# Two normalisations moved from VectorE to ScalarE, and the row counters of a routed token tower computed another way

## The chip, the cores and the metric

One core of a Trainium2 chip runs the whole program. The metric is the device time of one execution in microseconds (us), the median of several executions; lower is better.

## The reference, cut to what matters

```python
# x: 64 sequences of 256 token ids, D = 256
h = _L0_tok_ref(x, ...)     # embedding + one-head attention + residual + LayerNorm (gamma, beta)
h = h + _L0_attn_ref(_layernorm(h), ...)    # 16 heads of 16, ALiBi, causal
h = h + _L0_ffn_ref(_layernorm(h), ...)     # each token goes to the one expert of 32 with the largest logit

def _layernorm(x, axis=-1, eps=1e-05):
    m = jnp.mean(x, axis=axis, keepdims=True)
    v = jnp.var(x, axis=axis, keepdims=True)
    return (x - m) / jnp.sqrt(v + eps)
...
    logits = x_flat @ router_w.T + router_b
    routed_idx = jnp.argmax(logits, axis=-1)
    y_all = jax.vmap(expert_mlp)(weights1, bias1, weights2, bias2)
    out_flat = y_all[routed_idx, jnp.arange(n)]
```

There are three normalisations: the first belongs to the token layer, the second stands ahead of the 16-head attention, the third ahead of the router and the experts.

## The kernel before, in words

The program has two stages. In the first, 64 sequences go one after the other through attention and routing; a sequence is two tiles of 128 tokens by 256 channels, in float32. In the second, 160 blocks of 128 rows (one expert each) are read back from a table of rows in memory, put through their expert and scattered to the output. The change touches the first stage alone.

The first stage is a software pipeline written out by hand. The work of a sequence is cut into some 75 named steps. `PLACES` gives each step a place on each engine that takes part in it, counted in heads (16 heads make one iteration). `plan` sorts the steps of one engine by their place modulo 16, and `run_iterations` emits them in that order for every iteration, each for the sequence that the whole part of the place names: a place of -12 on VectorE means 12 heads ahead of that sequence's first head. So one iteration holds the 16 heads of sequence n, the token layer of n+2 and n+3, the normalisation and projections of n+1, the output and router of n-1, and the row counting of n-2 and n-3. A place sets only the order on its own engine; all else is held together by semaphores. Every engine works strictly in order, so a step that waits holds up all that is behind it on that engine.

The steps that the text speaks of:

- `scores`, `weights`, `turn`, `evacuate`, `mix` (once for each head; `mix` once for four): PE makes the scores of a head (L1209, L1210); VectorE adds the ALiBi bias and takes the maximum (L876); ScalarE takes the exponential and the row sums (L684); PE transposes it (L1217); VectorE copies it out of PSUM for even heads (L887), ScalarE for odd ones (L694); PE multiplies by the values (L1233). PE may be at most two heads ahead of VectorE, since there are two buffers of scores.
- `norm1`, `norm2`, `norm3` (VectorE, `normalize`, L822): (x - mean) * rstd, two instructions of 128x256 each, into `xhat`, `xn`, `xf`. Ahead of each stand `stats` (L810) and `aggregate` (L816) on VectorE, and `rstd_of` (L528, L530) on GpSimd. The mean and rstd of the third are kept in two columns of the row buffer `h2`.
- `affine` (L537, L542) and `residual` (L548), GpSimd: h1 = xhat * gamma + beta, and h1 plus a bias.
- `norm_turn`, `router_turn`: PE transposes `xn` or `xf` (L1120), ScalarE copies the result (L651, L706). `project_q`, `project_k`, `project_v` (L1126, L1133) follow; the queries and keys are split in three bfloat16 parts by ScalarE (L664), VectorE (L863) and GpSimd (`split_q`, `split_k`, L555, L557), and SyncE stacks the parts by DMA (L449). `scores` of the sequence waits for all of them.
- `gather` (L510), `embed` (L519, L523), GpSimd: the rows of the embedding, by two indirect DMAs, and two additions.
- `take_mix` (ScalarE, L700), `scale_mix` (VectorE, L900), `out2` (PE, L1133), `hidden_rows` (VectorE, L907): the output of the attention.
- `rank` (PE, L1264 to L1269): for each token and expert the next free row of the expert (`row_at`, added by a float32 product of one row of ones with `row_at`, L1264) plus the number of earlier tokens of this sequence that chose the expert (bfloat16 products of `tri` and `ones` with the one-hot choice). `take_rank` (VectorE, L964) copies the three counts out.
- `over`, `fresh`, `fresh_two`, `beyond`, `diagonal`, `spread` (VectorE, L971 to L1006): how many new blocks each expert needs. `before` (PE, L1274): a float32 product of `ones_f` with `spread`, which gives the number of the first new block. `gap`, `jump`, `position`, `pick_rank`, `sum_rank`, `place` (VectorE), `next_limit` and `place` (GpSimd; the latter scatters the rows by L595) follow.

```python
            def normalize(i, dst, src, s):
                mean, scale = moments(i, s)
                for t in range(TT):
                    last = v.tensor_scalar(dst[:, t, :], src[:, t, 0:D], mean[:, t, 0:1], scale[:, t:t + 1], ALU.subtract, ALU.mult)
                return last
```

Of the kernel before, what the change touches and what calls it, by code (L numbers as in the profile page):

```python
# [39 lines left out]
    "embed": dict(Pool=-40.59),  # L40
    "embed_turn": dict(ACT=-37.02, PE=-37.38),
    "tok_qk": dict(ACT=-35.35, PE=-35.88, DVE=-34.19),
    "tok_v": dict(PE=-32.2, DVE=-31.6),
    "tok_scores": dict(PE=-34.08),
    "tok_softmax": dict(DVE=-33.39, ACT=-33.74),
    "tok_turn": dict(ACT=-31.28, PE=-31.43, DVE=-28.2),
    "tok_mix": dict(PE=-29.56, DVE=-28.34),
    "tok_out": dict(PE=-27.76, DVE=-26.57),
    "stats1": dict(DVE=-25.61),
    "aggregate1": dict(DVE=-23.32),  # L50
    "rstd1": dict(Pool=-19.1),
    "norm1": dict(DVE=-19.45),
    "affine": dict(Pool=-14.18),
    "residual": dict(Pool=-8.33),
    "stats2": dict(DVE=-15.49),
    "aggregate2": dict(DVE=-14.35),
    "rstd2": dict(Pool=-12.77),
# [1 line left out]
    "norm_turn": dict(PE=-11.67, ACT=-11.33),
    "project_q": dict(ACT=-9.17, PE=-9.61, DVE=-8.12),  # L60
    "project_k": dict(PE=-8.82, ACT=-8.62, DVE=-5.24),
    "project_v": dict(ACT=-7.65, PE=-7.18),
    "split_q": dict(Pool=-3.43),
    "split_k": dict(Pool=1.12),
    "stack": dict(SP=14.84),
    "scores": dict(PE=0.32),
    "weights": dict(ACT=1.23, DVE=1.14),
    "turn": dict(PE=2.9),
    "evacuate": dict(ACT=2.56, DVE=3.17),
    "mix": dict(PE=7.65),  # L70
    "recip": dict(DVE=18.5, Pool=21.94),
    "take_mix": dict(ACT=19.12),
    "recip_turn": dict(PE=19.69),
    "scale_mix": dict(DVE=20.62),
    "out2": dict(PE=21.55),
    "hidden_rows": dict(DVE=22.38),
    "stats3": dict(DVE=22.89),
# [15 lines left out]
    "fresh": dict(DVE=39.76),
    "fresh_two": dict(DVE=39.92),
    "beyond": dict(DVE=40.86),
    "diagonal": dict(DVE=40.98),
    "spread": dict(DVE=41.13),
    "before": dict(PE=41.78),
    "gap": dict(DVE=41.77),
    "jump": dict(DVE=43.45),  # L100
    "carry": dict(DVE=46.0),
    "position": dict(DVE=43.78),
    "next_row": dict(DVE=46.61),
    "next_limit": dict(Pool=59.28),
    "pick_rank": dict(DVE=43.89),
    "sum_rank": dict(DVE=46.21),
    "place": dict(DVE=46.41, Pool=50.68),
# [1255 lines left out]
```

## Time and profile before

| what | value |
|---|---|
| median of 3 executions | 2214.63 us (2214.46 to 2215.59) |
| the profiled execution's own time | 2213.21 us |
| its span, first to last instruction | 2211.5 us |
| PE / PE weight load | 2062.9 us (93%) / 1652.3 us (75%) |
| VectorE (DVE) | 2002.2 us (91%) |
| ScalarE (ACT) | 1691.8 us (77%) |
| GpSimd (POOL) | 1359.1 us (61%) |
| mean granted TensorE clock | 0.985 |

The busy times are a mean over unlike stages: a start, the 64 sequences, the end of the routing and the 160 expert blocks. PE's matmuls are pipelined, so that its records overlap and a busy PE can still be waiting; what it can do is read from the distance between the starts of its rows.

### The profile page before, as it was taken

Reading aid. Unit: us, or ns where it says so; the run is one execution under the profiler, and the core shown is the slowest. Engines: PE = TensorE matmul, PEld = TensorE weight load, DVE = VectorE, ACT = ScalarE, POOL = GpSimd, SP = SyncE. Lnnn points to the kernel's source line nnn. Section 1 sums busy time; section 2 is a strip of 40 time slices with the busy share of each in tenths; the row PEclk is TensorE's granted clock in tenths of the full one; section 3 lists DMA queues with packets and bytes.
Section 4 is the critical chain, followed back from the end, with each engine's and each line's share of the span. In section 5 each row is a group of like instructions: output and inputs, shape, how many; then the busy total and the mean of one; then the engine's idle time right before and its main releaser. Section 6 shows DMA issues by size and latency. Waiting matters only on the chain.

```text
span 2211.5 us, 62676 instructions
## 1 busy us (share of the span) xinstructions
PE 2062.9 (93%) x16710; PEld 1652.3 (75%) x16710; DVE 2002.2 (91%) x8424; ACT 1691.8 (77%) x6113; POOL 1359.1 (61%) x1849
## 2 busy tenths in 40 slices
PE   4899999999999999999999999999999999839997
PEld 3687777777777777777777877777777777627775
DVE  3699999999999999999999999999999999945664
ACT  1688888888888888888888888888888888816775
POOL 4556666666666666666666666666666665426776
PEclk9999999999999999999999999999999999969999
DMA  8555544444544444444545444455554443424674
GB/s 211 78 83 88 85 81 81 78 79 81 88 88 85 80 81 78 79 81 88 88 88 83 77 80 79 79 88 88 88 79 82 75 71 65 69 56 138 206 212 143
DMA packets 195740, 206.02 MB, mean 93 GB/s; under 512 B 36663, under 2 KB 183102, under 8 KB 195393
## 3 DMA queue, kind: packets, MB, share of 16 engines
q1 hardware_dynamic: 175426, 151.11, 39.5%
q0 software_dynamic: 19968, 50.90, 9.0%
q8 instruction: 143, 2.34, 0.5%
q14 instruction: 203, 1.66, 0.4%
...
## 4 chain that ended last, share of the span: by engine, by line
PE 60%; DVE 19%; issue 11%; ACT 4%; POOL 3%; DMA 2%; SPq 0%; DVEq 0%; POOLq 0%; ACTq 0%
PE ps_t L1217 12%; PE ps_b L1126 12%; PE ps_y L1233 9%; PE ps_a L1133 8%; DVE sc L876 4%; ACT pr L684 3%; PE ps_b L1160 3%; PE ps_s L1210 3%; PE ps_c L1120 3%; POOL out_dram L606 3%; DVE onehot L954 3%; PE ps_a L1175 2%; DVE h L804 2%; DVE xhat L822 2%; PE ps_s L1209 2%
## 5 line engine op out<-in xcount | busy, mean ns | idle before, releaser
L684 ACT ACTIVATE pr<-sc,nmax 128x128 f32<-128x128 f32 (+1 forms) x2048 | 908.3, 447 | 125.5 <-DVE nmax L876 117.0
L876 DVE CUSTOM_DVE_ANT_0 sc<-ps_s,alibi 128x128 f32<-128x128 f32 (+1 forms) x2048 | 642.0, 349 | 13.3 <-PE ps_s L1210 5.6
L1217 PE MATMUL ps_t<-ident,pr 128*128 128x128 f32 x3072 | 523.7, 279 | 7.1 <-ACT pr L684 3.9
L1217 PEld LDWEIGHTS ps_t<-ident,pr 128*128 128x128 f32 x3072 | 357.5, 143 | 75.4 <-issue 25.6
L684 ACT ACTIVATION_READ_ACCUMULATOR pr<-sc,nmax 128x1 f32 x2048 | 392.2, 192 | 0.0
L694 ACT ACTIVATE w_room<-ps_t 128x384 f32<-128x384 f32 x512 | 247.5, 483 | 97.4 <-PE ps_t L1217 97.4
L887 DVE COPY w_room<-ps_t 128x384 f32<-128x384 f32 x512 | 282.7, 552 | 9.0 <-PE ps_t L1217 4.3
L1210 PE MATMUL ps_s<-kst,qst 96*128 96x256 bf16 x1024 | 277.5, 271 | 0.0
L1209 PE MATMUL ps_s<-kst,qst 96*128 96x128 bf16 x1024 | 227.0, 222 | 8.2 <-DMA kst<-part 5.7
L523 POOL TENSOR_TENSOR xb<-x,tok_bias 128x512 f32<-128x512 f32 x64 | 81.5, 1273 | 236.6 <-DVE h L804 236.5
L1233 PE MATMUL ps_y<-w_room,vpad 128*32 128x256 f32 (+1 forms) x4096 | 220.2, 333 | 0.7 <-ACT w_room L694 0.7
L595 POOL DMA_INDIRECT rows_dram<-h,place_i x128 | 130.7, 1021 | 75.0 <-POOL h L590 53.6
L1233 PEld LDWEIGHTS ps_y<-w_room,vpad 128*32 128x32 f32 x4096 | 107.1, 109 | 85.3 <-issue 41.5
L876 DVE DVE_READ_ACCUMULATOR2_ANT nmax<- 128x1 f32 x2048 | 164.9, 81 | 0.4
L510 POOL DMA_INDIRECT x<-in_tok_emb_dram,ids x128 | 133.2, 1041 | 40.5 <-issue 30.2
L557 POOL TENSOR_TENSOR part<-rest,part 128x512 bf16<-128x512 f32 x128 | 149.8, 1170 | 10.7
L537 POOL TENSOR_TENSOR xg<-xhat,gamma 128x512 f32<-128x512 f32 x64 | 81.5, 1273 | 100.2 <-DVE xhat L822 100.2
L810 DVE BATCH_NORM_STATS2 bn<-h 128x6 f32<-128x256 f32 x384 | 142.0, 410 | 0.8 <-POOL h L542 0.6
L1210 PEld LDWEIGHTS ps_s<-kst,qst 96*128 96x128 bf16 x1024 | 101.6, 99 | 38.1
L1126 PE MATMUL ps_a<-xnT,wq 128*128 128x256 f32 x512 | 121.2, 379 | 1.6 <-DVE h L804 0.9
L1133 PE MATMUL ps_c<-wo,ynT 128*128 128x256 f32 x512 | 121.3, 379 | 0.9 <-DVE ynT L900 0.9
L1133 PE MATMUL ps_a<-wv,xnT 128*128 128x256 f32 x512 | 121.1, 379 | 0.2 <-DVE rest L863 0.2
...
## 6 DMA issues: line engine op xcount, KB each, us to landing
qst<-part SPq DMA_DIRECT2D x384, 128.0 KB
kst<-part SPq DMA_DIRECT2D x384, 128.0 KB
alibi<-rows_dram SPq DMA_DIRECT2D x160, 132.0 KB, 2.6
...
x<-in_tok_emb_dram,ids POOLq DMA_INDIRECT x128, 5.6
rows_dram<-h,place_i POOLq DMA_INDIRECT x128, 2.5
...
```

What stands on the lines that cost most here:

```text
L557: g.tensor_tensor(part[i][:, 2, :, :], rest[i][:], part[i][:, 1, :, :], ALU.subtract).then_inc(part3_ready, 1)
L684: last = s_.activation(pr[h % 2][:, c0:c1], sc[h % 2][:, c0:c1], ACT.Exp, bias=nmax[:, h % 2, t:t + 1], scale=-1.0, accum_out=sums[s.par][ ...
L694: s_.activation(prT[h % (2 * QUADS)], ps_t[1][:, 0:3 * P], ACT.Copy).then_inc(prT_odd, 1)
L810: last = v.bn_stats(bn[i][:, t, :], src[:, t, 0:D])
L876: last = v.tensor_tensor_reduce(out=sc[h % 2][:, c0:c1], in0=ps_s[h % 2][:, c0:c1], in1=alibi[:, head_of(h), c0:c1], scale=-(DH ** -0.5), ...
L887: v.tensor_copy(prT[h % (2 * QUADS)], ps_t[0][:, 0:3 * P]).then_inc(prT_even, 1)
L1126: last = m.matmul(dst, w[c], xt[:, c, :], start=(c == 0), stop=(c == CC - 1))
L1133: last = m.matmul(dst[:, t * n:(t + 1) * n], xt[:, c, t * P:(t + 1) * P], w[:, c, :], start=(c == 0), stop=(c == CC - 1))
L1209: m.matmul(dst[:, 0:P], q[:, hd, 0:P], k[:, hd, 0:P], start=True, stop=True)
L1210: m.matmul(dst[:, P:3 * P], q[:, hd, P:2 * P], k[:, hd, :], start=True, stop=True).then_inc(scores_done, 1)
L1217: last = m.transpose(ps_t[h % 2][:, i * P:(i + 1) * P], pr[h % 2][:, i * P:(i + 1) * P], ident[:])
L1233: last = m.matmul(ps_y[rows, gr * T + half * P:(gr + 1) * T], w, probs[:, T:3 * P] if half else probs[:, 0:T], start=(odd == 0 and half == ...
```

## The change

`norm2` and `norm3` leave VectorE. In their place VectorE makes a small `shift` = -mean * rstd of 128x2 elements (`shift2`, `shift3`), and ScalarE computes rstd * x + shift, with a scale and a bias for each partition, two instructions of 128x256 for each step. The row count `row_at` is no longer added by a float32 product in `rank`: `take_rank` on VectorE adds it as it reads PSUM. Two bfloat16 products with `ones` become one that is twice as wide. `spread` becomes bfloat16 (its values are small whole numbers), so that `before` is one bfloat16 product. The three semaphores `passed_sp`, `passed_pool` and `passed_dve`, which nothing waits for, become one. And `PLACES` is another table: nearly all places differ.

```diff
+            def norm2(s):
+                act.wait_ge(shift_ready[1], s.n + 1)
+                if later(s):
+                    act.wait_ge(xnT_done, s.n)
+                scale = moments(1, s)[1]
+                for t in range(TT):
+                    last = s_.activation(xn[:, t, :], h1[:, t, 0:D], ACT.Identity, bias=shift[1][:, t:t + 1], scale=scale[:, t:t + 1])
+                last.then_inc(xn_ready, 1)
...
-            def norm2(s):
+            def shift2(s):
                 dve.wait_ge(rstd_ready[1], s.n + 1)
                 if later(s):
-                    dve.wait_ge(xnT_done, s.n)
-                normalize(1, xn, h1, s).then_inc(xn_ready, 1)
+                    dve.wait_ge(xn_ready, s.n)
+                mean, scale = moments(1, s)
+                v.scalar_tensor_tensor(out=shift[1][:], in0=mean[:, :, 0], scalar=-1.0, in1=scale, op0=ALU.mult, op1=ALU.mult
+                                       ).then_inc(shift_ready[1], 1)
...
-                v.tensor_copy(ranks[:].rearrange("p t e -> p (t e)"), ps_c[:, 0:3 * E]).then_inc(ranks_ready, 1)
+                v.tensor_tensor(ranks[:], ps_c[:, 0:3 * E].rearrange("p (t e) -> p t e", e=E), row_at[:, None, :].to_broadcast([P, 3, E]),
+                                ALU.add).then_inc(ranks_ready, 1)
...
-                if later(s):
-                    pe.wait_ge(row_ready, s.n)
                 dst = ps_c[:, 0:3 * E]
-                m.matmul(dst, ones_f[0:1, :], row_at[0:1, None, :].to_broadcast([1, 3, E]), start=True, stop=False, skip_group_check=True)
-                m.matmul(dst[:, 0:E], tri[:], onehot[:, 0, :], start=False, stop=False, skip_group_check=True)
-                m.matmul(dst[:, E:2 * E], ones[:], onehot[:, 0, :], start=False, stop=False, skip_group_check=True)
-                m.matmul(dst[:, 2 * E:3 * E], ones[:], onehot[:, 0, :], start=False, stop=False, skip_group_check=True)
+                m.matmul(dst[:, 0:E], tri[:], onehot[:, 0, :], start=True, stop=True, skip_group_check=True)
+                m.matmul(dst[:, E:3 * E], ones[:], onehot[:, 0, None, :].to_broadcast([P, TT, E]), start=True, stop=False, skip_group_check=True)
...
-                m.matmul(ps_c[:, 0:E], ones_f[:], spread[:], start=True, stop=True).then_inc(before_done, 1)
+                m.matmul(ps_c[:, 0:E], ones[0:E, :], spread[:], start=True, stop=True).then_inc(before_done, 1)
```

`norm3` on ScalarE and `shift3` on VectorE are the same with `h2`, `xf` and index 2. Of `PLACES` three of some 75 lines:

```diff
-    "gather": dict(Pool=-50.53),
+    "gather": dict(Pool=-47.92),
-    "norm2": dict(DVE=-11.97),
+    "shift2": dict(DVE=-12.3),
+    "norm2": dict(ACT=-12.49),
-    "choose": dict(DVE=38.49),
+    "choose": dict(DVE=37.11),
```

How the table moves the instructions is shown at three places. The line numbers of the changed kernel stand up to 25 higher. ScalarE around the second normalisation, from one head's exponentials (`pr`) to the copy of the transposed tile (`xnT`), before:

```order
1018 L684 ACTIVATE pr,sums<-sc,nmax 128x128
1019 L684 ACTIVATE pr,sums<-sc,nmax 128x256
1020 L700 ACTIVATE yT<-ps_y 128x512
1021 L684 ACTIVATE pr,sums<-sc,nmax 128x128
1022 L684 ACTIVATE pr,sums<-sc,nmax 128x256
1023 L694 ACTIVATE w_room<-ps_t 128x384
1024 L684 ACTIVATE pr,sums<-sc,nmax 128x128
1025 L684 ACTIVATE pr,sums<-sc,nmax 128x256
1026 L651 ACTIVATE xnT<-ps_b 128x512
```

And now, with the new `norm2` (L711):

```order
1008 L687 ACTIVATE pr,sums<-sc,nmax 128x128
1009 L687 ACTIVATE pr,sums<-sc,nmax 128x256
1010 L703 ACTIVATE yT<-ps_y 128x512
1011 L711 ACTIVATE xn<-h,shift,rstd 128x256 x2
1012 L697 ACTIVATE w_room<-ps_t 128x384
1013 L687 ACTIVATE pr,sums<-sc,nmax 128x128
1014 L687 ACTIVATE pr,sums<-sc,nmax 128x256
1015 L654 ACTIVATE xnT<-ps_b 128x512
```

`take_mix` (`yT`) has moved behind the exponentials of the third head, `norm2` stands right behind it, and the exponentials of the next head come after both.

PE at the transposes of `xn`, before, where they stand ahead of one head's transposes (`ps_t`):

```order
1526 L1209 MATMUL ps_s<-kst,qst 128x128
1527 L1210 MATMUL ps_s<-kst,qst 128x256
1528 L1120 MATMUL ps_b<-ident,xn 128x128 x4
1529 L1217 MATMUL ps_t<-ident,pr 128x128 x3
```

And now:

```order
1566 L1242 MATMUL ps_t<-ident,pr 128x128 x3
1567 L1234 MATMUL ps_s<-kst,qst 128x128
1568 L1235 MATMUL ps_s<-kst,qst 128x256
1569 L1145 MATMUL ps_c<-ident,rexp 128x128 x4
1570 L1242 MATMUL ps_t<-ident,pr 128x128 x3
1571 L1145 MATMUL ps_b<-ident,xn 128x128 x4
1572 L1200 MATMUL ps_a<-wo,headT 128x256 x2
```

The transposes of `xn` have moved behind the next head's transposes, right ahead of `tok_out` (`headT`).

GpSimd from `split_q` to the second `rstd`, before (the first pair of L555, L557 is `split_q`, the second `split_k`; L569 is `name_expert`):

```order
330 L555 CAST part<-rest 128x512
331 L557 TENSOR_TENSOR part<-rest,part 128x512
332 L528 TENSOR_SCALAR ve<-mv 128x2
333 L530 TENSOR_TENSOR rstd<-ve,minus_half 128x2
334 L510 DMA x<-in_tok_emb_dram,ids 128x256 x2
335 L569 TENSOR_SCALAR h<-best 128x2
336 L555 CAST part<-rest 128x512
337 L557 TENSOR_TENSOR part<-rest,part 128x512
338 L537 TENSOR_TENSOR xg<-xhat,gamma 128x512
339 L542 TENSOR_TENSOR h<-xg,beta 128x512
```

And now:

```order
331 L558 CAST part<-rest 128x512
332 L560 TENSOR_TENSOR part<-rest,part 128x512
333 L551 TENSOR_TENSOR h1b<-h,attn_bias 128x512
334 L558 CAST part<-rest 128x512
335 L560 TENSOR_TENSOR part<-rest,part 128x512
336 L572 TENSOR_SCALAR h<-best 128x2
337 L513 DMA x<-in_tok_emb_dram,ids 128x256 x2
338 L540 TENSOR_TENSOR xg<-xhat,gamma 128x512
339 L545 TENSOR_TENSOR h<-xg,beta 128x512
340 L531 TENSOR_SCALAR ve<-mv 128x2
341 L533 TENSOR_TENSOR rstd<-ve,minus_half 128x2
```

The two indirect DMAs of `gather` now stand between `split_k` and `affine`, and `residual` (L551) between the two splits; the first `rstd` is made earlier, behind `embed`.

## Rows read from the trace of the kernel before

**Rows 1.** Page: each engine's busy us, share of the span, instructions.
```profile
PE 2062.9 (93%) x16710; PEld 1652.3 (75%) x16710; DVE 2002.2 (91%) x8424; ACT 1691.8 (77%) x6113; POOL 1359.1 (61%) x1849
```

**Rows 2.** Busy time by stretch: us, engines' busy us (instructions), granted clock, DMA.
```profile
71.00:1941.00 1870.00, 1818.06 (x15212) 1470.24 (x15212) 1829.34 (x7956) 1526.23 (x5588) 1159.20 (x1607) 1.00 0.47 80
```

**Rows 3.** Line L1209, a head's first scores: durations, first and last start.
```profile
L1209 PE MATMUL ps_s<-kst,qst x1024: 220/221/314, 71.2 to 1941.6; 96*128 96x128 bf16 x171
```

**Rows 4.** Timeline of VectorE in one iteration: start, us, what, [idle before].
```profile
1016.31 0.15 DVE L791 RECIPROCAL rsum<-sum 128x2 f32<-128x2 f32 x1
1016.38 1.11 DVE L822 TENSOR_SCALAR xn<-h,mv,rstd 128x256 f32<-128x256 f32 x2
1017.40 0.21 DVE L947 TENSOR_REDUCE best<-onehot_f 128x2 f32<-128x64 f32 x1
...
1022.33 1.01 DVE L954 TENSOR_TENSOR onehot<-rev,best 128x64 bf16<-128x64 f32 x1
...
1027.50 1.57 DVE L822 TENSOR_SCALAR xf<-h 128x256 f32<-128x256 f32 x2
1028.98 0.23 DVE L1006 SCALAR_TENSOR_TENSOR spread<-before,new_col,blocks_col 32x32 f32<-32x32 f32 x1
```

**Rows 5.** Timeline of GpSimd in the same iteration.
```profile
1006.53 1.27 POOL L537 TENSOR_TENSOR xg<-xhat,gamma 128x512 f32<-128x512 f32 x1 [1.68 <-DVE xhat L822]
...
1021.99 1.27 POOL L548 TENSOR_TENSOR h1b<-h,attn_bias 128x512 f32<-128x512 f32 x1
...
1027.40 1.19 POOL L557 TENSOR_TENSOR part<-rest,part 128x512 bf16<-128x512 f32 x1
```

**Rows 6.** Timeline behind the last head, GpSimd idle: the same VectorE operations.
```profile
1950.88 0.21 DVE L954 TENSOR_TENSOR onehot<-rev,best 128x64 bf16<-128x64 f32 x1
...
1953.56 0.73 DVE L822 TENSOR_SCALAR xf<-h 128x256 f32<-128x256 f32 x2 [0.49 <-POOL h L530]
```

**Rows 7.** Groups by form, ScalarE: busy us, mean ns, idle before.
```profile
L684 ACT ACTIVATE pr<-sc,nmax 128x256 f32<-128x256 f32 x1024 | 509.8, 498 | 0.0
...
L627 ACT ACTIVATE qkT<-ps_b,bq_scaled 128x256 f32<-128x256 f32 x64 | 29.2, 456 | 8.0 <-PE ps_b L1126 8.0
```

**Rows 8.** Timeline of PE in the same iteration.
```profile
1014.88 0.49 PE L1217 MATMUL ps_t<-ident,pr 128*128 128x128 f32 x3
1015.21 0.22 PE L1209 MATMUL ps_s<-kst,qst 96*128 96x128 bf16 x1
...
1015.47 0.86 PE L1233 MATMUL ps_y<-w_room,vpad 128*32 128x256 f32 x16
1016.26 0.66 PE L1120 MATMUL ps_c<-ident,rexp 128*128 128x128 f32 x4
...
1017.94 0.22 PE L1209 MATMUL ps_s<-kst,qst 96*128 96x128 bf16 x1
...
1018.11 0.60 PE L1120 MATMUL ps_b<-ident,xn 128*128 128x128 f32 x4
...
1021.27 1.89 PE L1126 MATMUL ps_a<-xnT,wq 128*128 128x256 f32 x8
1023.39 0.46 PE L1264 MATMUL ps_c<-row_at,ones_f 1*128 1x96 f32 x2 [0.23 <-DVE onehot L954]
1023.78 0.19 PE L1265 MATMUL ps_c<-onehot,tri 128*128 128x32 bf16 x1
...
1023.92 0.53 PE L1217 MATMUL ps_t<-ident,pr 128*128 128x128 f32 x3
1024.29 1.89 PE L1126 MATMUL ps_b<-xnT,wk 128*128 128x256 f32 x8
1026.02 0.22 PE L1209 MATMUL ps_s<-kst,qst 96*128 96x128 bf16 x1
```

**Rows 9.** Groups by form: GpSimd's `gather`, PE's float32 product of `before`.
```profile
L510 POOL DMA_INDIRECT x<-in_tok_emb_dram,ids x128 | 133.2, 1041 | 40.5 <-issue 30.2 <-DMA ids<-in_ids_dram 6.3 <-DVE rest L863 3.9
...
L1274 PE MATMUL ps_c<-spread,ones_f 32*128 32x32 f32 x128 | 26.1, 283 | 7.2 <-DVE spread L1006 7.2
```

More of the change, by code:

```diff
@@ L37 @@
 PLACES = {
-    "ids": dict(SP=-55.9),
-    "gather": dict(Pool=-50.53),
[L40 to L57, printed above, removed]
-    "norm2": dict(DVE=-11.97),
[L59 to L77, printed above, removed]
@@ L93 @@
[L93 to L107, printed above, removed]
+    "ids": dict(SP=-52.37),
@@ new lines @@
+    "rstd1": dict(Pool=-26.3),
+    "norm1": dict(DVE=-20.13),
+    "affine": dict(Pool=-14.52),
+    "residual": dict(Pool=-2.38),
+    "stats2": dict(DVE=-15.0),
+    "aggregate2": dict(DVE=-14.64),
+    "rstd2": dict(Pool=-12.94),
+    "shift2": dict(DVE=-12.3),
+    "norm2": dict(ACT=-12.49),
+    "norm_turn": dict(PE=-11.02, ACT=-11.85),
+    "project_q": dict(ACT=-9.13, PE=-10.02, DVE=-8.66),
+    "project_k": dict(PE=-8.93, ACT=-8.19, DVE=-5.08),
+    "project_v": dict(ACT=-7.29, PE=-7.55),
@@ new lines @@
+    "split_q": dict(Pool=-3.11),
+    "split_k": dict(Pool=-1.8),
+    "stack": dict(SP=25.87),
+    "scores": dict(PE=0.45),
+    "weights": dict(ACT=1.12, DVE=1.14),
+    "turn": dict(PE=2.89),
+    "evacuate": dict(ACT=2.85, DVE=3.63),
+    "mix": dict(PE=7.62),
+    "recip": dict(DVE=18.73, Pool=19.77),
+    "take_mix": dict(ACT=19.44),
+    "recip_turn": dict(PE=20.46),
+    "scale_mix": dict(DVE=20.81),
+    "out2": dict(PE=21.5),
+    "hidden_rows": dict(DVE=22.29),
+    "stats3": dict(DVE=23.0),
@@ new lines @@
+    "over": dict(DVE=39.73),
+    "fresh": dict(DVE=39.86),
+    "fresh_two": dict(DVE=40.45),
+    "beyond": dict(DVE=40.27),
+    "diagonal": dict(DVE=40.74),
+    "spread": dict(DVE=41.52),
+    "before": dict(PE=41.16),
+    "gap": dict(DVE=41.72),
+    "jump": dict(DVE=42.32),
+    "carry": dict(DVE=47.51),
+    "position": dict(DVE=45.01),
+    "next_row": dict(DVE=55.09),
+    "next_limit": dict(Pool=56.17),
+    "pick_rank": dict(DVE=46.86),
+    "sum_rank": dict(DVE=46.88),
+    "place": dict(DVE=49.53, Pool=52.04),
@@ L226, in build @@
         rstd = [sb(f"rstd{i}", [P, TT]) for i in range(2)]
+        shift = [sb(f"shift{i}", [P, TT]) for i in range(3)]
         xhat = sb("xhat", [P, TT, D])
@@ L346, in build @@
         mv_ready = [sem(f"mv_ready{i}") for i in range(3)]
+        shift_ready = [sem(f"shift_ready{i}") for i in range(3)]
         xhat_ready, xn_ready = sem("xhat_ready"), sem("xn_ready")
```

89 lines of the change are left out of this document (54 added, 35 removed).

## The prediction

> **What bounds the kernel now.** I read the page first for the balance, the stretches for where the time lies, and then one iteration of the timelines of VectorE, PE, ScalarE and GpSimd side by side. On the page four engines lie between 61% and 93% [rows 1], which decides nothing, since starts and the expert stage are mixed in. The stretches do. The heads run from 71 to 1941 us: the first scores start at 71.2 us, the 1024th head's at 1941.6 [rows 3], which is 1870.4 us for 63.94 sequences, 29.25 us a sequence. In that stretch VectorE is idle for 1870.0 - 1829.3 = 40.7 us, 0.64 us a sequence [rows 2]. PE is idle for 52 us by its records, but these overlap, so its real load has to be counted from starts [rows 8]. A head's scores take 0.17 us from start to start (1017.94 to 1018.11), or 0.26 where the mix follows; its three transposes 0.33; a mix 0.79; a product like the keys' (8 records) 1.73 (1024.29 to 1026.02). By these, a sequence has: scores 12 x 0.17 + 4 x 0.26 = 3.1; transposes 16 x 0.33 = 5.3; mixes 4 x 0.79 = 3.2; Q, K, V, `out2` and `tok_qk` 5 x 1.73 = 8.7; `tok_scores`, `tok_mix`, `tok_out` of half that size 2.6; five blocks of four transposes at 0.44 = 2.2; `tok_v` and `logits`, 8 records each at the 0.11 of a transpose, 1.8; `rank` 0.53 (23.39 to 23.92) and `before` 0.3 [rows 8, 9]. The sum is 27.7 us, rounded up at each step; I take 27.5. So **VectorE is the bound (28.6 of 29.25 us), and PE comes 1.1 us behind it**, with 1.75 us in which it waits. One such wait shows: the query product is followed only after 2.12 us, not 1.73, since `rank` wants the one-hot choice [rows 8]. ScalarE has 1526.2 / 63.94 = 23.9 us of work, GpSimd 18.1 [rows 2].
>
> **What the change takes from VectorE.** The two norms cost it 1.02 us (16.38 to 17.40) and 1.48 us (27.50 to 28.98) a sequence [rows 4], though the same `xf` pair took 0.73 us once GpSimd was still [rows 6]. The rest is a collision: `xf` starts inside GpSimd's L557, which ends at 1028.59, and `onehot` (1.01 us, against 0.21 with GpSimd idle) ends just behind GpSimd's L548, at 1023.26 [rows 4 to 6]. The removed instructions are 4 for each sequence, 2.50 us. Added are two `shift` instructions of 128x2; the nearest row is the reciprocal of 128x2, 0.15 us and 0.07 from its start to the next [rows 4], so 0.15 to 0.3 for both, of which I take 0.15. `take_rank` reads one more operand over the same 96 columns: I take 0.05. VectorE: 28.6 - 2.5 + 0.2 = **26.3 us**.
>
> The page "Advanced Engine Details and Errata" (VectorE Performance Modes) of the Trainium skill says that VectorE's second port to SBUF is shared with GpSimd, so that each blocks the other in the two-port modes. The trace agrees, with the 1.57 us of `xf` against 0.73 [rows 4, 6].
>
> **What it takes from PE.** In `rank` the float32 product goes (0.39 us, 23.39 to 23.78), and one of the five bfloat16 products of 0.03 us each. `before` goes from two records of 283 ns [rows 9] to one of the small bfloat16 kind: between 0.2 and 0.35 us, taken as 0.25. Together 0.65, and PE has **26.85 us**. It is then the engine with the most work, 0.55 us above VectorE.
>
> **What it puts on ScalarE.** Four instructions of 128x256. Rows of that width take 498 ns from SBUF with a bias for each partition, and 456 from PSUM [rows 7]; some 0.1 us of a row overlaps with the next, so 0.4 us each and 1.6 a sequence: 25.5 us. A second operand for each partition (the scale) has no row; below, it can't cost less than nothing, and above I allow 0.1 us each, a quarter of the instruction: 25.5 to 25.9, still the third engine. For that operand the Trainium skill's page "ScalarE: Activation LUTs" (What ACT_TABLE_LOAD costs) gives about 93 ns; by it ScalarE would be at 25.9. The same page (Rules for kernel authors) advises VectorE for additions and multiplications, and speaks against the move. Row for row it is right here, 4 x 0.4 us against 2 x 0.73 undisturbed [rows 6, 7]; but the row with the collision costs VectorE 1.48, and the engine that gets the work has 5 us free.
>
> **The places.** Nearly everything is reordered, and for most of it I see the same distances as before. Three handoffs are new.
> - `norm2`: PE transposes `xn` right behind the transposes of the third head, while ScalarE does the exponentials of that head, `yT` (0.5 us) and then `norm2`. From the transposes of the first head on, PE has 0.17 + 0.88 (mix) + 0.33 + 0.17 + 0.44 + 0.33 = 2.3 us to do before it wants `xn` [rows 8]; ScalarE has exponentials 0.9, `yT` 0.5, `norm2` 0.8 to 1.0, and some 0.2 of signals at each end, 2.6 to 2.8. So PE waits 0.3 to 0.5 us a sequence. Behind the waiting instruction stand `tok_out` and the next scores.
> - GpSimd: `gather` (two indirect DMAs, some 2.5 us) now stands between `split_k` and `affine`, where before `affine` started when `xhat` was there [rows 5]. From VectorE's `project_k` on, GpSimd needs 1.9 (`split_k`: L557's 1.2 and the cast ahead of it) + 0.2 + 2.5 (`gather`: two of 1.04 and their issue) + 2.9 (`affine`: two of 1.27 and the signals) = 7.5 us until h1 is there [rows 5, 9]; VectorE has about 7.6 us of work until `stats2` asks for it. That is even, so I count nothing, and a rival stands on it.
> - `choose` comes some 1.5 heads earlier against `rank`, so that PE's wait for it (0.39 us above) goes.
>
> The start and the end (71 us ahead of the heads, 270 us behind them) keep their chains. At the end `norm3` has one more hop, some 0.3 us for each of the last sequences, against 0.6 saved in `rank` and `before`: nothing.
>
> **The sum.** PE 26.85 us + 0.4 for `xn` + 0.2 for all other waits = 27.45 us a sequence, 1.8 less than 29.25. Over 63.94 sequences: 115 us. The profiled execution took 2213.2 us, 1.4 less than the median of the runs; 2213.2 - 115 = **2098 us**. A measurement of this kernel can tell about 0.2%, 4.4 us, from no change.
>
> **The rivals.**
> 1. *PE runs nearly without waits.* ScalarE is far enough ahead at `norm2`, and the reordering is as good elsewhere: 26.9 us, 2.35 x 63.94 = 150 us, 2063 us. For it: VectorE managed within 0.64 us of its limit before. Against: three engines within 1.4 us of each other cannot all be free of waits. 0.14.
> 2. *VectorE stays the bound by new collisions.* Its two-input and float32 SBUF operations wait whenever GpSimd adds or multiplies. GpSimd's seven operations of about 1.2 us a sequence now stand elsewhere: `norm1` falls under `split_k`'s subtraction (up to 0.9 us), `spread`, `jump`, `pick_rank` or `carry` may fall under `split_q`, `residual` and `affine` (up to 1 us each), while the old one of `onehot` (0.8) may go. Two full ones more than before give 26.3 + 2.0 = 28.3 us, 0.95 x 63.94 = 61 us saved, 2152 us. For it: the collisions are certain where they fall, and 0.55 us more is enough for VectorE to be the bound again. Against: old ones go too, and a short wait is as likely as a full one. 0.19.
> 3. *Slower: GpSimd's way from `split_k` to h1 decides.* VectorE stops at `stats2` with the next heads' `weights` behind it; the loop is `project_k`, `split_k`, `gather`, `affine`, `stats2`. It decides from the point where h1 comes more than 1.8 us late each time; if the DMA issues are held up and it comes 2.5 us late, a sequence takes 30.0 us, 48 us in all are lost, 2261 us. For it: there is no slack in my count. Against: GpSimd has 18 us of work in 27, and a lag of that size needs its rows to be a third longer than they are. 0.05.
> 4. *No difference*: the norms' time on VectorE comes back whole, as waits for ScalarE. 2213 us. 0.02.
>
> The forecast itself has 0.60. The range 2062 to 2152 reaches to rivals 1 and 2 and takes in the bounds of ScalarE's operand (0.4 x 64 = 26 us, if all of it came on PE's path). Faster 0.93, within 0.2% 0.02, slower 0.05.
>
> **What would show it.** Between the first and the last scores some 1755 us in place of 1870; VectorE idle for over 1 us a sequence, PE with L1264's like gone and its waits in front of the transposes of `xn`; the four new ScalarE rows at 0.45 to 0.6 us; no row of `xf` or `xn` on VectorE. I would be wrong if VectorE were still over 97% busy in that stretch (rival 2), or if `stats2` waited for GpSimd by more than a microsecond (rival 3).

## The result: 3.6% slower

| kernel | median | against the kernel before, 95% interval |
|---|---|---|
| before, in the same session | 2214.55 us (2211.86 to 2215.59) | |
| changed | 2293.53 us (2290.41 to 2294.47) | 1.0356 [1.0338, 1.0374] |

The forecast was 2098 us, range 2062 to 2152; the change loses 79 us instead. The page of the changed kernel, and a head's first scores, answer to [rows 1, 3]:

```profile
PE 2021.0 (88%) x16454; PEld 1626.6 (71%) x16454; DVE 1979.1 (86%) x8295; ACT 1807.2 (79%) x6369; POOL 1359.5 (59%) x1849
...
L1234 PE MATMUL ps_s<-kst,qst x1024: 220/221/315, 73.5 to 2021.5; 96*128 96x128 bf16 x171
```

The heads now run from 73.5 to 2021.5 us, 30.47 us a sequence against 29.25. Of the 79 us lost, 1948.0 - 1870.4 = 78 lie here; the start and the expert stage kept their length to within 3 us, as forecast. The stretches of the changed kernel, columns as in [rows 2]:

```profile
71.00:1000.00 929.00, 847.99 (x7118) 690.57 (x7119) 856.93 (x3704) 781.14 (x2781) 555.00 (x759) 0.99 0.48 79
1000.00:1900.00 900.00, 823.91 (x6935) 671.88 (x6934) 839.24 (x3628) 755.82 (x2688) 548.81 (x765) 0.99 0.47 78
```

No engine is full any more. VectorE is busy 1696.2 of 1829 us, 28.3 us of a sequence of 30.5 (28.6 of 29.25 before): it has hardly less to do and stands idle for 2.2 us. The list of waits (engine, tile and line, who released it, total us, times, longest) tells where the others stand:

```profile
ACT xf L720 <- DVE shift L944: 96.9, 62, 6.7
PE ps_c L1295 <- DVE spread L1031: 94.2, 64, 5.0
...
DVE h L824 <- PE ps_a L1200: 53.0, 61, 3.6
...
PE ps_b L1145 <- ACT xn L711: 42.6, 64, 2.4
```

Two places. The first is the chain `diagonal`, `shift3`, the next head's `weights`, `spread` on VectorE. Its timeline there:

```profile
1006.93 0.34 DVE L1017 TENSOR_TENSOR beyond<-ranks,limit 128x64 f32<-128x64 f32 x1
1007.19 0.18 DVE L1009 SCALAR_TENSOR_TENSOR blocks_new<-over,fresh 128x32 f32<-128x32 f32 x1
1007.41 1.06 DVE L1024 CUSTOM_DVE_ANT_0 diag<-blocks_new,ident 32x32 f32<-32x32 f32 x1
1008.40 0.07 DVE L1024 DVE_READ_ACCUMULATOR2_ANT new_col<- 32x1 f32 x1
1008.40 1.26 DVE L944 SCALAR_TENSOR_TENSOR shift<-h 128x2 f32<-128x2 f32 x1
1009.59 0.27 DVE L898 CUSTOM_DVE_ANT_0 sc<-ps_s,alibi 128x128 f32<-128x128 f32 x1
...
1010.15 0.24 DVE L1031 SCALAR_TENSOR_TENSOR spread<-before,new_col,blocks_col 32x32 bf16<-32x32 f32 x1
```

GpSimd at the same time:

```profile
1007.27 1.16 POOL L560 TENSOR_TENSOR part<-rest,part 128x512 bf16<-128x512 f32 x1
1008.39 1.26 POOL L551 TENSOR_TENSOR h1b<-h,attn_bias 128x512 f32<-128x512 f32 x1
```

A row of two elements for each partition takes 1.26 us, and ends when GpSimd's addition does (1009.66 against 1009.65); `diag`, 32x32, ends with GpSimd's subtraction ahead of it. The price on the other engines, TensorE first and ScalarE below it:

```profile
1010.44 0.18 PE L1295 MATMUL ps_c<-spread,ones 32*128 32x32 bf16 x1 [1.38 <-DVE spread L1031]
...
1028.07 0.66 PE L1145 MATMUL ps_b<-ident,xn 128*128 128x128 f32 x4 [0.65 <-ACT xn L711]
```

```profile
1009.70 1.09 ACT L720 ACTIVATE xf<-h,shift 128x256 f32<-128x256 f32 x2 [1.47 <-DVE shift L944]
...
1026.92 1.10 ACT L711 ACTIVATE xn<-h,shift,rstd 128x256 f32<-128x256 f32 x2
```

The second place is `xn`: TensorE stands 0.65 us ahead of its transposes, and `tok_out`, which is queued behind them, comes late for VectorE, which waits 0.8 us for it (L824). Other collisions took the place of old ones. The groups of VectorE, columns as in [rows 7], of the kernel before:

```profile
L1035 DVE TENSOR_TENSOR beyond<-ranks,position 128x64 f32<-128x64 f32 x60 | 65.8, 1097 | 2.1
L954 DVE TENSOR_TENSOR onehot<-rev,best 128x64 bf16<-128x64 f32 x60 | 59.7, 995 | 0.0
...
L822 DVE TENSOR_SCALAR xhat<-h,mv,rstd 128x256 f32<-128x256 f32 x124 | 48.3, 431 | 0.0
...
L1053 DVE CAST place_i<-place_f 128x2 int32<-128x2 f32 x60 | 28.0, 467 | 0.0
L999 DVE CUSTOM_DVE_ANT_0 diag<-blocks_new,ident 32x32 f32<-32x32 f32 x60 | 15.0, 250 | 0.1
```

And of the changed one:

```profile
L842 DVE TENSOR_SCALAR xhat<-h,mv,rstd 128x256 f32<-128x256 f32 x118 | 86.0, 769 | 0.0
L944 DVE SCALAR_TENSOR_TENSOR shift<-h 128x2 f32<-128x2 f32 x58 | 72.5, 1249 | 0.0
L1024 DVE CUSTOM_DVE_ANT_0 diag<-blocks_new,ident 32x32 f32<-32x32 f32 x58 | 61.8, 1065 | 2.0
...
L1017 DVE TENSOR_TENSOR beyond<-ranks,limit 128x64 f32<-128x64 f32 x58 | 36.4, 628 | 0.0
...
L978 DVE TENSOR_TENSOR onehot<-rev,best 128x64 bf16<-128x64 f32 x58 | 17.6, 303 | 2.0
...
L1060 DVE TENSOR_TENSOR beyond<-ranks,position 128x64 f32<-128x64 f32 x57 | 12.3, 215 | 0.0
...
L1078 DVE CAST place_i<-place_f 128x2 int32<-128x2 f32 x57 | 7.7, 135 | 0.0
```

Gone: 0.88 us of the second `beyond`, 0.69 of `onehot`, 0.33 of `place_i`, 1.9 us a sequence. New: 2 x 0.34 of `xhat`, 1.1 of `shift3` (the undisturbed `shift2` takes 0.14), 0.8 of `diag`, 0.4 of the first `beyond` (233 ns before), 3.0 us.

### The profile page after: what moved, and what is told of

Read it like the earlier page. It is cut to its first block, busy times and chain, and to the rows that moved or that the text cites. A ratio compares the mean times of both kernels' runs of the same rounds, so it can differ in the third digit from the quotient of the medians.

```text
span 2292.2 us, 62417 instructions
## 1 busy us (share of the span) xinstructions
PE 2021.0 (88%) x16454; PEld 1626.6 (71%) x16454; DVE 1979.1 (86%) x8295; ACT 1807.2 (79%) x6369; POOL 1359.5 (59%) x1849
## 4 chain that ended last, share of the span: by engine, by line
PE 60%; issue 14%; ACT 13%; DVE 6%; POOL 3%; DMA 2%; SPq 1%; ACTq 0%; DVEq 0%; POOLq 0%
PE ps_t L1242 10%; PE ps_b L1151 9%; ACT pr L687 8%; PE ps_c L1158 7%; PE ps_a L1158 7%; PE ps_y L1258 6%; PE ps_a L1151 5%; PE ps_s L1235 3%; ACT xn L711 3%; POOL out_dram L609 3%; PE ps_a L1200 2%; PE ps_b L1185 2%; DVE sc L898 2%; PE ps_b L1145 2%; DVE shift L944 2%
## 5 line engine op out<-in xcount | busy, mean ns | idle before, releaser
L1242 PE MATMUL ps_t<-ident,pr 128*128 128x128 f32 x3072 | 530.1, 282 | 27.2 <-ACT pr L687 27.0
L687 ACT ACTIVATION_READ_ACCUMULATOR pr<-sc,nmax 128x1 f32 x2048 | 397.2, 194 | 0.0
L909 DVE COPY w_room<-ps_t 128x384 f32<-128x384 f32 x512 | 279.2, 545 | 30.1 <-PE ps_t L1242 28.7
L531 POOL TENSOR_SCALAR ve<-mv 128x2 f32<-128x2 f32 x128 | 28.8, 225 | 351.1 <-DVE mv L836 351.0
L558 POOL CAST part<-rest 128x512 bf16<-128x512 f32 x128 | 78.0, 610 | 202.4 <-issue 198.8
L720 ACT ACTIVATE xf<-h,shift 128x256 f32<-128x256 f32 x128 | 69.9, 593 | 96.9 <-DVE shift L944 96.9
L830 DVE BATCH_NORM_STATS2 bn<-h 128x6 f32<-128x256 f32 x384 | 137.4, 412 | 0.9 <-POOL h L545 0.7
```

The source lines that it names most:

```text
L687: last = s_.activation(pr[h % 2][:, c0:c1], sc[h % 2][:, c0:c1], ACT.Exp, bias=nmax[:, h % 2, t:t + 1], scale=-1.0, accum_out=sums[s.par][ ...
L830: last = v.bn_stats(bn[i][:, t, :], src[:, t, 0:D])
L909: v.tensor_copy(prT[h % (2 * QUADS)], ps_t[0][:, 0:3 * P]).then_inc(prT_even, 1)
L1242: last = m.transpose(ps_t[h % 2][:, i * P:(i + 1) * P], pr[h % 2][:, i * P:(i + 1) * P], ident[:])
```

## The experiments

Fourteen kernels ran on the chip. Besides the medians I give the usual length of one sequence: the distance between the starts of one VectorE row (`onehot_f`) in successive iterations, as most of the some 54 iterations in the middle of the run show it. It is free of the fill and, as will be seen, of the clock; where two lengths are about equally frequent, both stand. Before it is 29.4 us, in the changed kernel 30.5.

| run | median us | ratio to before, 95% interval | usual sequence us |
|---|---|---|---|
| e1 new code, old order | 2400.17 | 1.0836 [1.0818, 1.0854] | 31.7 or 33.2 |
| e2 old code, new order | 2383.67 | 1.0766 [1.0745, 1.0787] | 32.2 |
| e3 `before` later | 2293.45 | 1.0381 [1.0331, 1.0431] | 30.5 |
| e4 `residual` earlier | 2238.69 | 1.0107 [1.0090, 1.0124] | 29.7 |
| e5 = e4 and seven places | 2241.30 | 1.0122 [1.0105, 1.0139] | 29.8 |
| e6 = e5 and `norm_turn` | 2189.77 | 0.9897 [0.9881, 0.9914] | 28.9 |
| e7 counters alone, old order | 2202.86 | 0.9953 [0.9937, 0.9970] | 29.3 |
| e8 `norm2` back on VectorE | 2377.18 | 1.0740 [1.0722, 1.0758] | 31.5 or 33.1 |
| e9 = e6 and `project_v` | 2149.47 | 0.9707 [0.9691, 0.9724] | 28.2 |
| e10 `norm_turn` alone | 2285.37 | 1.0324 [1.0307, 1.0341] | 29.7 or 31.2 |
| e11 = e4 and `norm_turn` | 2191.30 | 0.9903 [0.9886, 0.9919] | 28.9 |
| e12 old order, mended | 2264.84 | 1.0231 [1.0214, 1.0248] | 30.4 |
| e13 = e10 and `shift3` | 2195.74 | 0.9920 [0.9904, 0.9937] | 28.9 |
| e14 = e11 and `project_v` | 2171.70 | 0.9808 [0.9792, 0.9824] | 28.5 |

### Is it the code or the order?

e1 has the changed code in the order of the kernel before; the new steps stand where the norms stood.

```diff
 (the table of the kernel before, with the changed code)
-    "norm2": dict(DVE=-11.97),
+    "shift2": dict(DVE=-11.97),
+    "norm2": dict(ACT=-12.1),
-    "norm3": dict(DVE=25.0),
+    "shift3": dict(DVE=25.0),
+    "norm3": dict(ACT=25.65),
```

> All edits of the code, in the old order: the table of before, shift2 and shift3 on VectorE at the places that the norms had, norm2 on ScalarE at -12.1 and norm3 at 25.65. Theory A (the order): the loss comes from handoffs that the new table makes, PE's `before` waiting for `spread` above all, so the code alone is faster than before: VectorE 2.4 us a sequence less, PE 0.65 less, some 1.2 to 1.8 us of it kept, 2100 to 2140 us. Theory B (ScalarE): the norms on ScalarE make PE and VectorE wait for it in any order: 2230 to 2300 us.

2400 us, beyond both ranges. Here the handoffs are the largest waits. TensorE's timeline at `xn` and `xf`:

```profile
1016.09 0.66 PE L1145 MATMUL ps_b<-ident,xn 128*128 128x128 f32 x4 [1.00 <-ACT xn L711]
...
1029.92 0.98 PE L1145 MATMUL ps_c<-ident,xf 128*128 128x128 f32 x4 [1.72 <-ACT xf L720]
```

TensorE waits 2.7 us a sequence for ScalarE's two norms, and VectorE, with 27.1 of 32.2 us busy, stands behind TensorE. Collisions are there too (`shift3` 1.10, `onehot` 0.92, `shift2` 0.65 us). So the operations could not be exchanged in place without loss: the norms on ScalarE were done too late for TensorE there. e2 is the other half, the code of before in the new table:

```diff
 (the table of the changed kernel, with the code of before)
-    "shift2": dict(DVE=-12.3),
-    "norm2": dict(ACT=-12.49),
+    "norm2": dict(DVE=-12.3),
-    "shift3": dict(DVE=25.05),
-    "norm3": dict(ACT=24.59),
+    "norm3": dict(DVE=25.05),
```

> The code of before (norms on VectorE, float32 products) with the new table, the norms at the places of the shifts. Theory A: slower than the changed kernel's 2293 us, since the same waits meet more work on VectorE: 2330 to 2400 us. Theory B: the norms back on VectorE take the waits for ScalarE away, 2200 to 2260 us.

2384 us: the new order is 169 us worse for the old code, with VectorE busy for some 30.6 of 32.2 us and TensorE waiting 1.17 us for `spread`, 1.0 for `row_at`, 0.8 for h. The order is made for the new code, and even so the two lose together.

e7 takes only the counters' part of the change (the bfloat16 products, `row_at` added by VectorE) into the old order.

```diff
-                v.tensor_copy(ranks[:].rearrange("p t e -> p (t e)"), ps_c[:, 0:3 * E]).then_inc(ranks_ready, 1)
+                v.tensor_tensor(ranks[:], ps_c[:, 0:3 * E].rearrange("p (t e) -> p t e", e=E), row_at[:, None, :].to_broadcast([P, 3, E]),
+                                ALU.add).then_inc(ranks_ready, 1)
...
-                m.matmul(dst, ones_f[0:1, :], row_at[0:1, None, :].to_broadcast([1, 3, E]), start=True, stop=False, skip_group_check=True)
...
-                m.matmul(ps_c[:, 0:E], ones_f[:], spread[:], start=True, stop=True).then_inc(before_done, 1)
+                m.matmul(ps_c[:, 0:E], ones[0:E, :], spread[:], start=True, stop=True).then_inc(before_done, 1)
```

> The kernel before with only the row counters changed (row_at added by VectorE, one wide product for two, `before` in bfloat16), in the old order, the norms on VectorE. PE has 0.65 us a sequence less, VectorE the same work. If VectorE bounds the kernel before, as the prediction has it: 2205 to 2220 us. If PE's load counts too: 2170 to 2195 us.

10 us are won (0.9953 [0.9937, 0.9970]), 2 us below the range for a VectorE bound: of the 0.4 us a sequence that TensorE has less to do, under half is seen, and VectorE is still busy for 28.9 of 29.3 us. This supports VectorE as the main bound of the kernel before; TensorE's load counts a little. e8 puts `norm2` back on VectorE in the changed kernel, with its old code, at the place of `shift2`.

```diff
-    "shift2": dict(DVE=-12.3),
-    "norm2": dict(ACT=-12.49),
+    "norm2": dict(DVE=-12.3),
```

> The changed kernel, in the new order, with norm2 alone back on VectorE, in the place of shift2. Theory B (the way of xn over ScalarE costs PE 0.9 and VectorE 0.8 us of waiting): faster than 2293, by 20 to 60 us. Theory C (collisions and VectorE's load decide, the xn wait is small change): VectorE has 0.65 us a sequence more and gains the waits of 0.65: 2270 to 2310 us.

2377 us, 84 more than the changed kernel and beyond both ranges. Taking `norm2` off ScalarE alone wins nothing back. But the 84 us are not the worth of the norm on ScalarE either. `xn` costs VectorE 0.72 us for the 0.14 of `shift2`, and the rows behind it slide, so that `onehot` (0.26 us in the changed kernel) now falls beside GpSimd and takes 1.96:

```profile
1002.74 1.96 DVE L966 TENSOR_TENSOR onehot<-rev,best 128x64 bf16<-128x64 f32 x1
```

```profile
1003.33 1.27 POOL L521 TENSOR_TENSOR x<-x,pos 128x512 f32<-128x512 f32 x1
```

TensorE's wait for `spread` grows from 1.40 to 2.2 us, and the clock falls in 23 of the 54 middle iterations (5 in the changed kernel), which costs 1.6 us each time, as e10 will show. So e8 does not clear ScalarE's norms; their handoff is tried by itself in e6 and e10.

### Is it where TensorE waits?

e3 puts `before` behind the next head's scores and transposes on TensorE, so that `spread` has more time.

```diff
-    "before": dict(PE=41.16),
+    "before": dict(PE=41.91),
-    "gap": dict(DVE=41.72),
+    "gap": dict(DVE=42.2),
```

> The changed kernel with two places moved: PE's `before` behind the next head's scores and transposes (41.16 to 41.91), VectorE's `gap` behind that head's weights (41.72 to 42.2). Theory A: PE's wait for `spread`, 1.7 us a sequence in the profile, shrinks by the 0.5 us of work put ahead of it and by what VectorE catches up; 0.7 to 1.5 us a sequence, 2200 to 2250 us. Theory B: no change, 2285 to 2300 us, the wait turns up in front of the next instruction.

Nothing changes. The wait for `spread` shrinks from 1.39 to 0.91 us and the one at the following transposes grows from 0.20 to 0.80: TensorE comes to the next thing that hangs on the same VectorE stretch. A later consumer doesn't help where the producer's engine is late as a whole.

### Is it the collision?

e4 moves GpSimd's `residual` away from `shift3`, eight heads earlier.

```diff
-    "residual": dict(Pool=-2.38),
+    "residual": dict(Pool=-10.6),
```

> The changed kernel with GpSimd's `residual` moved from between the splits to behind `embed` (-2.38 to -10.6), where GpSimd waits anyway. It no longer runs under `shift3`. Theory A with the collision as cause: `shift3` falls from 1.26 us to 0.15, `spread` and with it PE's `before` and ScalarE's norm3 come 1.1 us earlier: 50 to 80 us less, 2210 to 2245 us. If collisions are no cause: 2285 to 2300 us with `shift3` short all the same.

55 us are won by one row; `shift3` falls to 0.14 us. But `residual` is also a large row of GpSimd's own queue, and this alone doesn't say which of the two it was. e5 goes on with the other collisions that could be moved.

```diff
-    "norm1": dict(DVE=-20.13),
+    "norm1": dict(DVE=-18.7),
-    "position": dict(DVE=45.01),
+    "position": dict(DVE=45.2),
-    "shift3": dict(DVE=25.05),
+    "shift3": dict(DVE=24.2),
-    "diagonal": dict(DVE=40.74),
+    "diagonal": dict(DVE=41.2),
-    "spread": dict(DVE=41.52),
+    "spread": dict(DVE=41.25),
-    "before": dict(PE=41.16),
+    "before": dict(PE=41.91),
-    "gap": dict(DVE=41.72),
+    "gap": dict(DVE=42.2),
```

> The kernel of e4_residual_earlier with the other two collisions moved as well: `shift3` up to right behind the eighth head's weights (25.05 to 24.2), `diagonal` and `spread` behind the ninth's (40.74 to 41.2, 41.52 to 41.25), PE's `before` and VectorE's `gap` as in e3_before_later, `norm1` and `position` behind the thirteenth's (-20.13 to -18.7, 45.01 to 45.2), clear of the splits. Theory C (small VectorE operations wait for a GpSimd operation, and all that is behind them with them): diag 1.06 us and the xhat pair 1.55 us fall to 0.2 and 0.7; 1 to 1.6 us a sequence less than e4_residual_earlier, 2140 to 2180 us. If the way over ScalarE is the bound: within 15 us of 2239.

VectorE's busy time falls from 27.5 to 26.2 us a sequence, and the time stays. (The prediction's 26.3 us is near this by chance: it still held the old collisions.) The whole of it comes back as idle time:

```profile
1014.03 0.29 DVE L898 CUSTOM_DVE_ANT_0 sc<-ps_s,alibi 128x128 f32<-128x128 f32 x1 [1.46 <-issue]
```

The profile names no releaser here. On TensorE the ninth head's scores stand behind `project_v`, 1.73 us long. So VectorE's busy time did not set the pace any more. e6 takes away the one for `xn`: `tok_out` now comes before the transposes.

```diff
-    "norm_turn": dict(PE=-11.02, ACT=-11.85),
+    "norm_turn": dict(PE=-10.53, ACT=-10.8),
```

> e5_three_collisions_away with PE's transposes of `xn` behind `tok_out` and the next scores (-11.02 to -10.53) and ScalarE's copy of them one head later (-11.85 to -10.8). Theory B' (PE's place for them is too early for a norm on ScalarE): PE's wait for xn, 0.65 us, and VectorE's for `tok_out`, 0.8 us, go: 30 to 50 us less than e5_three_collisions_away. If only order of waits changes: within 10 us of it.

51 us more, and the kernel is faster than both (0.9897 [0.9881, 0.9914]). e10 makes this move alone, on the changed kernel.

> The changed kernel with a single move: the transposition of the second norm's result by TensorE, and its copy by ScalarE, stand about half a step later (behind the ninth part of the step before, as the planner counts), so that TensorE does the output product of the attention's own work ahead of it. Takes away TensorE's 0.64 us for xn and VectorE's 0.8 us for the output product, and none of the collisions of VectorE with GpSimd. If the handoff of norm2 is a cost of its own, 0.6 to 0.8 us a sequence go: 2240 to 2255 us. If the stretch behind the collisions (diag 1.06, shift3 1.26, then 1.38 and 1.47 us of waiting on TensorE and ScalarE) sets the pace alone, the time stays at 2280 to 2294 us.

The median falls by 8 us only, which was to mean that the collisions set the pace alone. The trace tells another story. The usual sequence has become 0.8 us shorter, 29.7 us, but in more than half of the iterations it is 31.2. Two successive ones, with columns as in [rows 2]:

```profile
1142.70:1174.00 31.30, 29.35 (x242) 23.91 (x245) 27.78 (x127) 26.15 (x93) 18.87 (x27) 0.95 0.45 78
1174.00:1203.60 29.60, 27.65 (x239) 22.75 (x238) 28.54 (x125) 25.81 (x93) 18.70 (x27) 1.00 0.49 82
```

The same work takes TensorE 1.7 us longer in the first. Its inside, in steps of 2 us, shows why; the granted clock is the third number from the right:

```profile
1154.70:1156.70 2.00, 1.51 (x10) 1.07 (x8) 2.00 (x3) 0.68 (x4) 2.00 (x2) 1.00 1.16 127
1156.70:1158.70 2.00, 0.89 (x7) 0.66 (x8) 1.88 (x11) 1.83 (x6) 0.12 (x1) 1.00 1.18 127
1158.70:1160.70 2.00, 2.00 (x12) 1.94 (x13) 1.75 (x9) 2.00 (x10) 0.66 (x2) 0.56 0.79 89
1160.70:1162.70 2.00, 2.00 (x22) 0.98 (x20) 1.47 (x6) 1.81 (x6) 1.74 (x3) 0.59 0.27 69
1162.70:1164.70 2.00, 2.00 (x16) 1.82 (x13) 1.07 (x7) 1.42 (x6) 1.69 (x2) 1.00 0.70 163
```

TensorE has just waited 1.40 us for `spread`, and then the granted clock is 0.56 and 0.59 for about 4 us, so mostly at the lower of its two levels (1.2 instead of 2.4 GHz). The fall costs 1.6 us; it happened in 29 of some 54 middle iterations of e10 and in 5 of the changed kernel's. So the clock takes back most of what the move gains. Why it falls so often here is not shown: the changed kernel has the same wait of 1.4 us for `spread` in every iteration. The two lengths of e1 differ in the same way: successive iterations of 33.3 and 31.7 us have a granted clock of 0.95 and 1.00, and there it falls behind the wait of 1.7 us for `xf`, in 28 of 54 iterations.

So the move is worth its 0.8 us a sequence only where the clock stays up. Both moves together, without the seven of e5, are e11:

```diff
-    "residual": dict(Pool=-2.38),
+    "residual": dict(Pool=-10.6),
-    "norm_turn": dict(PE=-11.02, ACT=-11.85),
+    "norm_turn": dict(PE=-10.53, ACT=-10.8),
```

> The changed kernel with the two moves that took time off, and nothing else: residual on GpSimd earlier (e4: -55 us) and the transposition of norm2's result later. The other moves of e5 (norm1, position, diagonal, spread, before, gap, shift3) are not made. If the two causes add and e5's moves are worth nothing, this comes to e6's 2190 us or within 10 us of it. If what e5 took from VectorE counts once the handoff is gone, this stands above e6 by 20 to 40 us: 2210 to 2230 us.

2191 us, the time of e6. By the usual sequence the causes add: 30.5 - 0.8 (e4) - 0.8 (e10) = 28.9, which is measured. By the medians they don't (55 and 8 against 102), for the clock. In e11 the wait for `spread` is 0.70 us and the clock falls in none of the middle iterations:

```profile
71.00:1000.00 929.00, 885.03 (x7505) 727.68 (x7505) 872.48 (x3907) 818.45 (x2928) 588.66 (x804) 1.00 0.50 83
```

e13 settles what e4 left open. `residual` stays where the change has it, and only the small victim is moved, three rows up.

```diff
 (on the kernel of e10)
-    "shift3": dict(DVE=25.05),
+    "shift3": dict(DVE=24.2),
```

> The kernel of e10_norm_turn_alone with one three-row move on VectorE: shift3 (128x2) stands ahead of beyond and diagonal, where GpSimd runs its one-input cast or has just ended rstd3, and GpSimd's residual stays where it is. e11 took 94 us from e10 by moving residual on GpSimd; that moved a big row of GpSimd as well as freeing shift3. If it was the collision that cost, moving the small victim instead of the big row gives nearly the same: shift3 falls from 1.26 to 0.14 us, ScalarE's wait for it (1.45 us) and TensorE's for the spread (1.40) shrink to under 0.7 us, and 1.2 to 1.5 us a sequence go: 2190 to 2210 us. If it was residual's early place itself (h1b ready sooner, GpSimd's queue in another order), this stays at 2270 to 2286 us.

2196 us, 90 below e10 and within 5 of e11. By the usual sequence it is 0.8 us, some 50 us in all; the other half of the 90 is the clock, which falls in 1 of the middle iterations in place of 29. VectorE and GpSimd in it:

```profile
1016.49 0.55 DVE L944 SCALAR_TENSOR_TENSOR shift<-h 128x2 f32<-128x2 f32 x1
1016.96 0.21 DVE L1017 TENSOR_TENSOR beyond<-ranks,limit 128x64 f32<-128x64 f32 x1
...
1017.31 1.03 DVE L1024 CUSTOM_DVE_ANT_0 diag<-blocks_new,ident 32x32 f32<-32x32 f32 x1
...
1019.29 0.28 DVE L1031 SCALAR_TENSOR_TENSOR spread<-before,new_col,blocks_col 32x32 bf16<-32x32 f32 x1
```

```profile
1016.41 0.61 POOL L558 CAST part<-rest 128x512 bf16<-128x512 f32 x1
1017.10 1.19 POOL L560 TENSOR_TENSOR part<-rest,part 128x512 bf16<-128x512 f32 x1
1018.26 1.27 POOL L551 TENSOR_TENSOR h1b<-h,attn_bias 128x512 f32<-128x512 f32 x1
```

`shift3` now waits for the end of a cast of 0.61 us instead of an addition of 1.27, and `beyond` behind it falls from 0.63 to 0.21; `diag` collides as before. GpSimd does the same rows in the same order. e11 left `shift3` in its place and e13 left `residual` in its own, and the two agree, so neither row's new place by itself explains the gain. **That a small VectorE row ran beside a long GpSimd row, in the chain that TensorE waits for, is shown as a cause of the loss.**

### What is left

e9 is e6 with TensorE's `project_v` behind the ninth scores, e14 the same on e11, so without the seven places of e5.

```diff
-    "project_v": dict(ACT=-7.29, PE=-7.55),
+    "project_v": dict(ACT=-7.29, PE=-7.45),
```

> The kernel of e6_and_norm_turn_later with one more move on TensorE: the V product of the token attention stands behind the ninth scores instead of ahead of them, as before the change. In e6 VectorE stands 1.46 us a sequence in its scores row (L898), with its busy time at 26.13 of 28.85 us: the scores come only after project_v's 1.73 us on TensorE. If that order is what holds VectorE up, the wait goes and with it up to 1.0 to 1.4 us a sequence: 28.85 goes to 27.5 to 27.9, 2105 to 2130 us. If TensorE (27.74 us busy) with its other waits is the bound, the same time is only waited at another row, and it stays at 2170 to 2195 us. Slower than e6 only if what VectorE's new place delays (v, the spread of the blocks) is needed sooner than the scores.

> The changed kernel with three moves and no other: residual earlier on GpSimd, the transposition of norm2's result later, and the V product behind the ninth scores (e9 has these three and the seven of e5 that take VectorE out of more collisions). e11 equalled e6, so without the third move e5's seven were worth nothing. If TensorE's order was the only limit left, this equals e9: 2145 to 2155 us. If VectorE (27.47 us busy in e11, 26.65 in e9) comes to count once TensorE's order is mended, this is 10 to 40 us above e9: 2160 to 2190 us.

2149 and 2172 us; e9 gained less than its first theory said and more than its second, and e14 is as its second said. The moves of e5, worth nothing at first (e11 against e6), are now worth 22 us. What was not settled: how much of that is collisions and how much the handful of other waits that the seven places touch. e9 is the fastest kernel of the study, 0.9707 [0.9691, 0.9724], with TensorE busy 27.6 of 28.2 us. At last, e12 mends the old order for the new operations:

```diff
 (on the kernel of e1)
-    "shift3": dict(DVE=25.0),
+    "shift3": dict(DVE=24.7),
-    "norm3": dict(ACT=25.65),
+    "norm3": dict(ACT=24.6),
-    "norm_turn": dict(PE=-11.67, ACT=-11.33),
+    "norm_turn": dict(PE=-10.66, ACT=-10.75),
```

> The changed operations in the order of the kernel before (as e1_new_code_old_order, 2400 us), with the places of the ScalarE norms mended: shift3 on VectorE and norm3 on ScalarE ahead of the eighth evacuation instead of behind it, and norm2's transposition later on TensorE and ScalarE. In e1 the handoffs of xf (1.69 us) and xn (1.01 us) and three collisions of VectorE with GpSimd (shift3 1.10, onehot 0.92, shift2 0.65 us) stand in one sequence. If the loss of e1 was handoffs, most of 2.5 us a sequence goes: 2240 to 2290 us. If it was the collisions, which mostly remain, it stays above 2330 us.

2265 us, 135 below e1, and still 52 above the kernel before. Some 45 of the 135 are the clock, which fell in 28 of 54 iterations of e1 and in none here. The rest fits the handoffs, since TensorE's waits for `xn` and `xf` shrink from 1.0 and 1.7 us to 0.5 each; but the same edit takes `shift3`, which `xf` waits for, out of its collision (1.10 to 0.12 us), and no run parts the two. That VectorE's load was not what e1 lost by is plain: it rises from 27.1 to 28.7 us, since the second `beyond` (1.07), `carry` (1.28) and `diag` (1.14) now collide. Neither order brought the change its gain as it was found.

## Why the prediction was wrong

- **The bound of before** was right in the main: VectorE (e7).
- **ScalarE's load** was right: 25.7 us for a forecast of 25.5 to 25.9. A norm's row takes 593 ns, and 0.49 us from start to start. The Trainium skill's page "ScalarE: Activation LUTs" (What ACT_TABLE_LOAD costs) gives some 93 ns for an operand read by pointer; 593 ns with two against 498 with one [rows 7] agrees.
- **TensorE's load** was nearly right. It lost some 0.7 us by its busy time (28.6 to 27.9), forecast 0.65; e7, with the counters alone, shows 0.4. Counted from start to start in the changed kernel it has 27.2 us, not 26.85: the transposes behind a mix take 0.38 us, not 0.33, and the half-size products 0.87 to 0.90.
- **VectorE's load is the first step that failed.** Forecast 26.3 us, measured 28.3. I took the old collisions as they were for every row that stayed, and gave the new order the same sum. They moved: 1.9 us went and 3.0 came, and the other 0.9 us is spread over a dozen small rows: `place_m` 0.13 to 0.17 us, `onehot_f` 0.1, `over`, `fresh` and the like under 0.1 each. The moved step's own replacement, priced at 0.07 us for `shift3`, cost 1.26: I took its price from a row with one operand, and it has two in SBUF. The Trainium skill's page "SBUF — State Buffer" (SBUF: two separate sides) says that a VectorE operation with two SBUF inputs and a GpSimd one that reads SBUF hold the shared ports one after the other, each for its whole instruction; the trace agrees, in the ends of 1009.66 and 1009.65 us above and in e13. Rival 2 had this mechanism, and nearly the load (28.3), but named `norm1`, `spread`, `jump`, `pick_rank` and `carry` as the victims; of these `norm1` was one, and `pick_rank` by 0.13 us.
- **The second step that failed is the sum.** "For most of it I see the same distances as before", and then the largest load plus 0.6 us of waits. The sequence takes 30.5 us, with VectorE busy for 93% of it and TensorE for 91%. Priced on VectorE alone, even rival 2 came to 2152 us, 141 below the truth. What was missing is that the collision falls between the end of `rank` and `spread`, where TensorE stands and waits (1.39 us), ScalarE waits for `shift3` (1.48) and VectorE then waits for both in its turn.
- **The handoff of `norm2`** was seen and mis-sized: 0.64 us on TensorE for a forecast of 0.3 to 0.5, and VectorE's 0.8 us behind it (L824) had no term. Together it costs 0.8 us a sequence (e10 by the usual sequence).
- **`rank`'s wait for the choice** went, as said: TensorE waits for `onehot` ahead of L1287 in one sequence of 64. **GpSimd's way to h1** (rival 3) held: `stats2` did not wait. The loss came by none of the three rivals' stories alone, and the one that ended on the slower side had the wrong place.
- **The clock** was in no term. It costs the changed kernel little (5 x 1.6 us), but e10 some 46 us (29 x 1.6), e1 as much, and e8 37.

With ten places moved, the changed kernel gained just over half of what was forecast: e9 is 63 us below the kernel before, for 116 forecast. How much of it is the change and how much the better order is open, as no run gives the old code such moves.
